# Prologue loads re-ordered, weight splits spread over the first steps, router products inside the first y product, last pair by halves

**Profile.** The page is one execution under the profiler, slowest core; times in us unless marked ns, Lnnn a source line. Parts: engine busy times, 40 slices in busy tenths (PEclk is TensorE's granted clock), DMA queues, the critical chain, the costliest instruction groups (busy, mean ns, idle before and its releaser), DMA issues.

```text
span 372.6 us, 7900 instructions
## 1 busy us (share of the span) xinstructions
PE 352.9 (95%) x2805; PEld 321.0 (86%) x2805; DVE 228.2 (61%) x601; ACT 83.5 (22%) x165; POOL 112.3 (30%) x84
## 2 busy tenths in 40 slices
PE   7784999989999999999999999999999999999996
PEld 6673976978889999998989899998989899999884
DVE  3477568795556748475556657484656567483542
ACT  4230407030130304022121304021221304030210
POOL 3812042413424240422424241413324242401110
PEclk9596999999999999999999999999999999999999
DMA  8639341331514233141514243242515141402202
GB/s 311 266 96 330 88 111 17 122 64 64 115 51 124 41 110 74 70 114 70 120 42 133 30 131 60 75 101 73 118 44 143 45 129 34 97 16 75 41 28 84
DMA packets 34862, 35.91 MB, mean 96 GB/s; under 512 B 8440, under 2 KB 26912, under 8 KB 34848
## 3 DMA queue, kind: packets, MB, share of 16 engines
q1 hardware_dynamic: 32976, 30.68, 31.1%
q10 hardware_dynamic: 1872, 5.05, 3.7%
HBM read 17.73 MB, written 9.46 MB: 73 GB/s over the span
## 4 chain that ended last, share of the span: by engine, by line
PE 83%; DVE 7%; DMA 6%; issue 2%; SPq 1%; ACT 0%; DVEq 0%
PE ps_c L1063 15%; PE ps_z L1148 8%; PE ps_z L1153 8%; PE ps_z L1149 7%; PE ps_y L1007 7%; PE ps_z L1120 7%; PE ps_z L1121 7%; PE ps_z L1129 6%; PE ps_y L1046 6%; PE ps_s L1023 3%; DMA xg<-x_sb 3%; DMA wk<-in_pair_w 3%; PE ps_s L1034 2%; PE ps_z L1103 2%; PE ps_t L1137 2%
## 5 line engine op out<-in xcount | busy, mean ns | idle before, releaser
L484 POOL TENSOR_TENSOR c_lo<-c_sb,c_hi 128x1024 fp32r<-128x1024 f32 x15 | 37.0, 2465 | 136.7 <-ACT c_hi L608 136.7
L1063 PE MATMUL ps_c<-toep_sb,xg 128*128 128x128 f32 x512 | 65.4, 282 | 4.3 <-DMA xg<-x_sb 4.2
L1063 PEld LDWEIGHTS ps_c<-toep_sb,xg 128*128 128x128 f32 x512 | 61.2, 196 | 5.7 <-DMA xg<-x_sb 3.8
L470 POOL TENSOR_TENSOR kT<-yT,qk 128x512 f32<-128x512 f32 x32 | 32.7, 1042 | 98.7 <-DVE yT L734 98.7
L1120 PE MATMUL ps_z<-a_hi,c_hi 128*128 128x264 f32 x224 | 60.0, 300 | 0.0
L878 DVE TENSOR_TENSOR o_sb<-ps_z,x_sb 128x512 f32<-128x512 f32 x32 | 22.0, 691 | 58.2 <-PE ps_z L1153 58.2
L1121 PE MATMUL ps_z<-a_lo,c_hi 128*128 128x264 f32 x224 | 56.6, 284 | 0.0
L1148 PE MATMUL ps_z<-b_hi,zt_hi 128*128 128x512 f32 x120 | 47.9, 399 | 2.5 <-DVE b_lo L721 1.7
L1149 PE MATMUL ps_z<-b_lo,zt_hi 128*128 128x512 f32 x120 | 47.1, 392 | 0.0
L1121 PEld LDWEIGHTS ps_z<-a_lo,c_hi 128*128 128x128 f32 x224 | 42.3, 189 | 0.0
L1120 PEld LDWEIGHTS ps_z<-a_hi,c_hi 128*128 128x128 f32 x224 | 42.3, 189 | 0.1
(11 more groups left out here) (155 smaller groups left out, 551.6 us busy)
## 6 DMA issues: line engine op xcount, KB each, us to landing
x_sb<-in_x SPq DMA_DIRECT2D x16, 512.0 KB, 3.6
out<-o_sb SPq DMA_DIRECT2D x32, 256.0 KB, 2.1
xg<-x_sb SPq DMA_DIRECT2D x124, 64.5 KB, 2.5
a_raw<-in_a_t ACTq DMA_DIRECT2D x4, 528.0 KB, 7.3
b_raw<-in_b_t ACTq DMA_DIRECT2D x4, 512.0 KB, 8.1
bias_bc<-bias_d SPq DMA_DIRECT2D x15, 128.0 KB, 2.9
wk<-in_pair_w SPq DMA_DIRECT2D x1, 512.0 KB, 9.9
toep_sb<-in_toep ACTq DMA_DIRECT2D x1, 512.0 KB, 4.2
```

The source lines that it names most:

```text
L470: nc.gpsimd.tensor_tensor(kT[:, tiles], yT[:, tiles], qk[:, tiles].unsqueeze(2).to_broadcast([P, 4, P]), ALU.mult).then_inc(k_rdy, 1)
L484: nc.gpsimd.tensor_tensor(c_lo[:], c_sb[:], c_hi[:].bitcast(F32), ALU.subtract).then_inc(clo_rdy, 1)
L1063: last = nc.tensor.matmul(ps_c[j][:, g * P:(g + 1) * P], xg[:, j, g, k:k + M], toep_sb[:, g, k, :], start=(k == 0), stop=(k == 1))
```

**Timings so far.**

- median of 3 runs: 374.68 us (374.63 to 375.05)
- profiled execution, its own time: 374.31 us
- its span in the profile: 372.6 us
- PE busy: 352.9 us (95%)
- DVE, ACT, POOL busy: 228.2, 83.5, 112.3 us
- PE busy in 0-10, 10-20, 20-30, 30-40 us: 7.48, 7.18, 7.81, 6.29 us
- granted TensorE clock in these stretches: 0.88, 0.61, 1.00, 0.66
- PE busy in 100-120 us: 19.79 us
- PE's longest wait for the masked attention tile (`attnT`), first 60 us: 0.9 us

**Task.**

```python
# 1. a per-sample 64x64 channel mix from a small network on cond
h = gelu(cond @ W0 + b0); h = gelu(h @ W1 + b1); att = softmax(h @ W2 + b2)      # (32, 8)
y = einsum('boi,bih->boh', einsum('bk,koi->boi', att, weight), x) + (att @ bias_k)[:, :, None]
# 2. sigmoid attention over the 64 rows, 4 heads, causal, signed weights bind q, k and v
s = einsum('bhtd,bhsd->bhts', y * q_bind, y * k_bind) * 256 ** -0.5
x = x + einsum('bhts,bhsd->bhtd', where(causal, sigmoid(4 * s), 0), y * v_bind)
# 3. grouped 9-tap convolution along 1024 (64 channels, 4 groups) plus context and bias
c = conv1d(x, weight9, groups=4, pad=4) + (cond @ c_weight.T)[:, :, None] + side
# 4. routed low-rank layer: 64 experts of rank 8, the best 16 of each row
g = softmax over the top 16 of (c @ Wq.T) @ keys.T, scattered to 64 experts
x = x + ((c @ A.T) * repeat(g, 8)) @ B.T * 2
```

**Modification.**

- The first form of `wk0` is loaded right behind `pp`, then x of pair 0, then `pm`, then the second form. The four loads of `a_raw` move from the start of ScalarE's queue to the end of its prologue, behind `toep_sb`. The loads of `b_raw` move from the first step to the second, behind the regrouping DMAs. x of the third pair is loaded ahead of the store of `agg_n`.
- PE's products on `ones` go from 8 to 5.
- The first pair's mixing weights are summed for all 128 partitions in one reduction, and then copied in two blocks.
- `bias_mask` of the first two steps stands ahead of `y_out`; the splits `a_high`, `a_low`, `b_low` have other places in the first steps.
- The first pair's two small router products stand in its step's `y_product`, no more in `z_first(0)`.
- `attn_x` takes its 12 products in another order.
- For the last pair, transposes, split and output product go by halves in two PSUM banks, and the last 512 output columns are computed, added and stored in two halves of 256.

```diff
-WARM = 8
+WARM = 5
@@ sync, prologue
             sp.dma_start(pp[:], pack_p).then_inc(pp_in, 16)
+            sp.dma_start(wk0[:, 0].rearrange("p s k -> p (s k)"), pair_w[:, 0:S * NK]).then_inc(wk0_in, 16)
+            load_pair((0, 0))
             sp.dma_start(pm[:], pack_m).then_inc(pm_in, 16)
-            load_pair((0, 0))
-            sp.dma_start(wk0[:].rearrange("p f s k -> p (f s k)"), pair_w).then_inc(wk0_in, 16)
+            sp.dma_start(wk0[:, 1].rearrange("p s k -> p (s k)"), pair_w[:, S * NK:2 * S * NK]).then_inc(wk0_in, 16)
             load_pair((0, 1))
@@ sync, step
                     agg_pair(1, wn_sb, wn_in)
+                    load_pair(nxt)
                     agg_store(1, agg_n)
...
-                if nxt is not None:
                     load_weights(nxt)
+                if nxt is not None and not is_first(c):
                     load_pair(nxt)
@@ sync, end
-            store((last, 1), 1)
+            for c in range(2):
+                sp.wait_ge(o_rdy, PAIRS * 2 + c)
+                sp.dma_start(out[(PAIRS - 1) * P:PAIRS * P, 512 + c * 256:768 + c * 256],
+                             o_sb[:, 1, c * 256:(c + 1) * 256]).then_inc(o_out[1], 16)
@@ scalar, prologue
-            a_load(0)
-            a_load(1)
-            a_load(2)
...
-            a_load(3)
...
             act.dma_start(toep_sb[:], toep).then_inc(toep_in, 16)
+            for i in range(PIECES):
+                a_load(i)
@@ scalar, step
                 if is_first(a):
-                    a_high(0)
-                    a_high(1)
                     agg_out(0, 0)
                 if is_first(c):
                     regroup_second(c)
+                    for i in range(PIECES):
+                        b_load(i)
...
                 if is_first(a):
                     agg_out(1, 0)
-                    for i in range(PIECES):
-                        b_load(i)
                     agg_out(1, 1)
+                    a_high(0)
                 if is_first(c):
+                    a_high(1)
                     a_high(2)
                     a_high(3)
-                if f is not None:
+                if is_last(f):
+                    zt_high_last(f)
+                elif f is not None:
                     zt_high(f)
@@ vector, pair_weights
+                nc.vector.reduce_sum(wkc[:, form], wk_prod[form], AX.X).then_inc(wkc_rdy, 1)
+                dve.wait_ge(wkc_rdy, form + 1)
                 for lo in (0, S):
-                    nc.vector.reduce_sum(dst[0][lo:lo + S, lo:lo + S], wk_prod[form][lo:lo + S],
-                                         AX.X).then_inc(done, 1)
+                    nc.vector.tensor_copy(dst[0][lo:lo + S, lo:lo + S], wkc[lo:lo + S, form]).then_inc(done, 1)
@@ vector, step
+                if a is not None and f is None:
+                    bias_mask(a, 0)
+                    bias_mask(a, 1)
                 if a is not None:
                     y_out(a)
+                if is_second(f):
+                    b_low(1)
+                    b_low(2)
...
-                elif a is not None:
-                    bias_mask(a, 0)
-                    bias_mask(a, 1)
                 if is_last(f):
                     final((f[0], 0), 1)
+                if a is not None:
+                    masked(a)
                 if is_second(a):
                     a_low(0)
-                    a_low(1)
-                if a is not None:
-                    masked(a)
...
                 if is_second(f):
-                    b_low(2)
                     b_low(3)
...
                     attn_out(a)
+                if is_second(a):
+                    a_low(1)
                 if is_first(f):
                     a_low(2)
                     a_low(3)
-                    b_low(0)
-                    b_low(1)
                 if f is not None:
                     final(f, 0)
+                if is_first(f):
+                    b_low(0)
@@ tensor, y_product
                     last.then_inc(y_mm, 1)
+                    if routed is not None and j == 0:
+                        query_turn(routed)
+                    if routed is not None and j == 1:
+                        route_product(routed)
@@ tensor, attn_x
-                for h in range(H):
-                    for i, (w, m) in enumerate(((m_hi, x_hi[par]), (m_hi, x_lo[par]),
-                                                (m_lo, x_hi[par]))):
-                        if h == 0 and i == 2:
-                            wait(pe, mlo_rdy, n * 2 + 2)
+                passes = ((m_hi, x_hi[par]), (m_hi, x_lo[par]), (m_lo, x_hi[par]))
+                for h, i in ((0, 0), (0, 1), (2, 0), (2, 1), (0, 2), (1, 0), (1, 1), (1, 2),
+                             (2, 2), (3, 0), (3, 1), (3, 2)):
+                    if (h, i) == (0, 2):
+                        wait(pe, mlo_rdy, n * 2 + 2)
@@ tensor, z_first
-                    if part == 0 and q == ROUTER_AT[0]:
-                        query_turn((0, 0))
-                    if part == 0 and q == ROUTER_AT[1]:
-                        route_product((0, 0))
@@ tensor, last pair
+            def out_last(pair, j):
+                n = number(pair)
+                pe.wait_ge(o_rdy, n * 2 - 1 + j)
+                width = 512 // (j + 1)
+                for c in range(j + 1):
+                    bank = (ps_z[j], ps_c[0])[c][:, 0:width]
+                    cols = slice(j * 512 + c * width, j * 512 + (c + 1) * width)
+                    for k in range(NT):
+                        pe.wait_ge(zhi_rdy, n + 1 + k // 2)
+                        nc.tensor.matmul(bank, zt_hi[:, k, :], b_hi[:, k, cols], start=(k == 0), stop=False)
+                        nc.tensor.matmul(bank, zt_hi[:, k, :], b_lo[:, k, cols], start=False, stop=False)
+                    for k in range(NT):
+                        pe.wait_ge(zlo_rdy, n + k // 2)
+                        last = nc.tensor.matmul(bank, zt_lo[:, k, :], b_hi[:, k, cols],
+                                                start=False, stop=(k == NT - 1))
+                    last.then_inc(o_mm, 1)
```

More of the change, by code:

```diff
@@ L144, in adaln_attn_ffn_kernel @@
         r_sb = sb("r_sb", [P, H, HD])
+        wkc = sb("wkc", [P, 2, S])
         xg = sb("xg", [P, 2, G, XW])
@@ L184, in adaln_attn_ffn_kernel @@
         zeros = sem("zeros")
+        wkc_rdy = sem("wkc_rdy")
         wk0_in = sem("wk0_in")
@@ L410, in _ @@
             step(None, None, (last, 1))
-            store((last, 1), 1)
+            for c in range(2):
+                sp.wait_ge(o_rdy, PAIRS * 2 + c)
+                sp.dma_start(out[(PAIRS - 1) * P:PAIRS * P, 512 + c * 256:768 + c * 256],
+                             o_sb[:, 1, c * 256:(c + 1) * 256]).then_inc(o_out[1], 16)
             sp.wait_ge(o_out[0], PAIRS * 16)
-            sp.wait_ge(o_out[1], PAIRS * 16)
+            sp.wait_ge(o_out[1], PAIRS * 16 + 16)
         @block.gpsimd
@@ L602, in zt_high, with zt_high_last @@
                                      ACT.Copy).then_inc(zhi_rdy, 1)
+            def zt_high_last(pair):
+                n = number(pair)
+                for k in range(2):
+                    act.wait_ge(t_mm, n + 1 + k)
+                    act.wait_ge(o_mm, n * 2)
+                    nc.scalar.activation(zt_hi[:, 2 * k:2 * k + 2].rearrange("p a b -> p (a b)"),
+                                         (ps_t, ps_s)[k][:, 0:2 * P], ACT.Copy).then_inc(zhi_rdy, 1)
             def conv_high(pair):
@@ L846, in zt_low, with zt_low_last @@
                                         ALU.subtract).then_inc(zlo_rdy, 1)
+            def zt_low_last(pair):
+                n = number(pair)
+                for k in range(2):
+                    dve.wait_ge(zhi_rdy, n + 1 + k)
+                    dve.wait_ge(o_mm, n * 2)
+                    nc.vector.tensor_tensor(zt_lo[:, 2 * k:2 * k + 2], (ps_t, ps_s)[k][:, 0:2 * P]
+                                            .rearrange("p (a b) -> p a b", a=2),
+                                            zt_hi[:, 2 * k:2 * k + 2].bitcast(F32),
+                                            ALU.subtract).then_inc(zlo_rdy, 1)
             def attn_out(pair):
@@ L886, in step @@
                     residual(c)
+                if is_first(a):
+                    dve.wait_ge(const_step, 11)
+                    dve.wait_ge(bias0_rdy, 1)
+                if is_second(a):
+                    dve.wait_ge(bias_in[1], 16)
+                if a is not None and f is None:
+                    bias_mask(a, 0)
+                    bias_mask(a, 1)
                 if a is not None:
                     y_out(a)
+                if is_second(f):
+                    b_low(1)
+                    b_low(2)
                 if is_first(a):
+                    dve.wait_ge(wk0_in, 32)
                     pair_weights(1, wn_sb, wn0_rdy)
-                    dve.wait_ge(const_step, 11)
                 if f is not None:
                     router(a, f)
-                elif a is not None:
-                    bias_mask(a, 0)
```

(66 more changed lines are left out.)

**Forecast.** PE, busy 95% of the span, was taken to bound the kernel. Savings of 1.0 + 2.4 + 0.3 + 2.9 + 0.9 + 1.0 + 0.8 = 9.3 us gave 365.4 us, between 361.8 and 369.2.

**Effect.** Slower: a run takes 0.81% more time than it did.

| | before | after |
|---|---|---|
| median of 5 runs | 374.68 us | 377.87 us (376.5 to 378.1) |
| ratio after / before, 95% interval | | 1.0081 [1.0063, 1.0098] |
| profiled execution, its own time | 374.31 us | 377.99 us |
| its span | 372.6 us | 376.3 us |
| PE busy | 352.9 us | 355.6 us |

What follows compares the result with a forecast made beforehand.

Steps and rivals of the forecast that it cites:

- 1.0 us from three fewer warming products: Start of the chain on cond: 3 fewer products on ones give 1.3 us, of which 1.0 was counted.
- 2.4 us from the wait for the first pair's mixing weights: First y product: its 2.4 us wait should go with the load's first half at the head, but no more.
- 0.3 us from the single reduction and earlier masks: First pair's attention chain: single reduction and earlier masks shorten it by about 0.3 us.
- 2.9 us from the wait for the regrouping: First convolution: regrouping without loads of B lands in about 3 us, removing a 3.3 us wait; minus 0.4 for masks.
- 0.9 us from a higher clock in the first convolution: 16 products after the regrouping wait, 3.55 us at clock 0.66: less idling brings back 0.9 of at most 1.8.
- 1.0 us from router and splits: Small waits up to 80 us: earlier router and respread splits take perhaps 1.0 us of them.
- 0.8 us at the end: End of the kernel: split by halves halves the final 0.69 us add and the last store's length, 0.8 us.
- The way to end slower: Second pair's z product: A loaded 10 us later and its squeezed splits hold up PE, about 376 us; slower 0.03.

**Why the prediction was wrong.**

The forecast was 365.4 us and faster, between 361.8 and 369.2; the kernel took 377.87 us. Nearly every wait that the forecast wanted gone did go. Two loads that the re-ordering pushed back, and that the forecast didn't price, cost more.

**The main cause.** The small transfers and short operations of the first 50 us now meet bulk work at two places. First, 2 MB of B are loaded while PE needs two 16 KB loads of the second pair's mixing weights: these take 8.39 us, PE waits 4.5 us, and 16 convolution products behind the wait take 3.41 instead of 1.78 us. With these loads back in their old place the kernel took 374.27 us (3.6 less), and behind the product that needs the mixing weights 375.03 us (2.8 less); in both, up to 1.0 us of the gain is the prologue's, where GpSimd's split of x happened to hit another operation. Second, `pm` is loaded behind 0.77 MB more of other data and lands at 8.3 us, and the late softmax runs into GpSimd's split of x. With `pm` in front again the kernel took 374.96 us (2.9 less). With both edits it took 371.6 us, 0.7% under the kernel before (ratio 0.9931 [0.9907, 0.9954]). So undoing the two takes away the whole loss of 3.2 us, and shows a gain of 3 us that they hid.

**1.0 us from three fewer warming products.** They end at 3.57 us, not 4.62, and the first weights are waited for, as said. But the products behind them are slower: the two weight loads of the first one take 0.50 us, against 0.30 before. The second Gelu starts at 5.18 us, against 5.58: 0.4 us, by the traces; no run had the old number with the rest of the change. Why they are slower stays open: the granted clock reads 1.00 there in both traces.

**2.4 us from the wait for the first pair's mixing weights.** The wait for the weights themselves went, as forecast. (The 1.6 MB that the forecast put ahead of their 512 KB load is `a_raw` on ScalarE's queue; on their own queue 1.06 MB stood ahead.) But the y product started 1.6 us later, not 2.4 us or more earlier. The step that failed is "with its first half at the head this wait should go, but no more than it": it looked only at what moved ahead. `pm` moved back, past 256 KB and 512 KB, and both the softmax and a PE product wait for it, 2.3 and 2.5 us. And one operation on 32x8 elements, 0.22 us before, took 2.40 us beside `x_lo`, GpSimd's split of x. Holding `x_lo` back, with `pm` still late, started the first y product at 13.82 instead of 15.93 us and took the kernel to 375.51 us. The Trainium skill has the rule, in "SBUF — State Buffer", section "Who interferes with whom": VectorE and GpSimd share a pair of ports under an exclusive lock, which a VectorE `tensor_scalar` or copy can need, and the loser blocks until the other instruction ends. The trace agrees: the stretched operation, a `tensor_scalar`, ended 0.02 us behind `x_lo`, with `pm` in front it was the copies of the mixing weights (2.31 us instead of 0.49), and with `x_lo` out of the way no softmax operation was stretched. By the recorded starts VectorE was first here, by 0.04 us, so they don't tell who gets the ports.

**0.3 us from the single reduction and earlier masks.** About right: multiplying, summing and copying the first mixing weights took 1.9 us instead of 2.1, and from the end of the first y product to the first m product it is 3.6 us instead of 3.9.

**2.9 us from the wait for the regrouping.** Right for that wait: without B beside it its transfers landed in 2.9 and 2.6 us (medians on the two queues; 6.4 and 7.2 before, 3 forecast), the wait fell from 3.3 us to nothing and the convolution started 1.7 us earlier, in spite of the later prologue. The 0.4 us taken off for the earlier masks were 0.7: PE waits 2.4 us for the second pair's `kT`, which GpSimd works out from y, and 1.7 before. Wrong was the silent premise that the loads of B, once taken from here, would stand where nobody waits. They met the 16 KB loads of `wn_sb` instead. Placed behind the product that needs these, they made the third pair's y product wait 2.5 us; with `pm` in front and B a step later again, they made the second pair's convolution wait 4.91 us. "DMA: Bandwidth & Descriptors" of the Trainium skill, section "Queues, rings and completion order", says that a DMA engine takes turns between its queues, a packet at a time. The trace goes with it as far as it reaches: while the small loads wait, there are packets of both queues in each 2 us, but the queue with B has 83 to 85% of the engines' time and the other 3 to 24% (34 to 38 us).

**0.9 us from a higher clock in the first convolution.** The first half did gain a little (3.10 us for its 16 products, 3.55 before), but the half behind the wait lost 1.6 us (3.41 against 1.78), as the clock granted in 40 to 50 us was 0.70, against 1.00 before. Where the wait was gone, that half took 1.95 us in the timeline, as before, where the changed kernel has 3.62.

**1.0 us from router and splits.** Hardly there: between the third pair's y product (+4.9 us) and the fifth m product (+4.6 us) 0.3 us come back. PE's wait for `b_lo`, up to 110 us, fell from 1.7 to 0.6 us, but those for the masked attention and for `xg` rose, from 1.5 to 1.9 and from 0.9 to 1.2 us.

**0.8 us at the end.** As forecast: from the last pair's first transpose to the end 10.5 us before, 9.7 after.

**The way to end slower** that the forecast named, PE held at the second pair's z product by late splits of A, didn't happen: A was loaded 14 us later, not 10, and still no wait of PE for `a_lo` stands in the trace. That the time came out near its 376 us is chance. It was the right kind of danger in the wrong place.

Not settled: x of the third pair now goes ahead of the store of `agg_n` on SyncE's queue. What share of the lost time that has, and what the new order inside `attn_x` gives by itself, wasn't tried.

**What to carry to other kernels.**

When a load is moved up, list what it moves back, and price each of those by its own first reader. Here 2 MB had no free place among the small round trips: in each of the four places tried something waited 2.5 to 4.9 us. Ask of every stretch which small transfer is waited for there, before moving the bulk into it. And when a chain of short VectorE operations shifts in time, look at what GpSimd does in the new place.

**What the runs showed of the hardware.**

- One VectorE operation on 32x8 float32 elements took 2.40 us instead of 0.22 beside a GpSimd subtraction of 2.34 us. Which operation is hit depends on hundredths of a microsecond: in the changed kernel the short one began 0.04 us before GpSimd's and was stretched; in the runs with `pm` late and the loads of B moved it began 0.06 us before and took 0.22 us, and the next-but-one was hit, on 32x128 elements, with 1.73 instead of 0.27 us.
- Two 16 KB transfers between SBUF tiles took 8.39 us to the end of the second, beside 2 MB of loads on the other queue. The 16 KB reads from DRAM that follow took up to 7.3 us with B beside them, in the two runs that load B behind `m_out` of the second step, and 1.9 to 2.1 us in the kernel before.
- SyncE's queue alone moved 1.31 MB in 4 to 8 us (327 GB/s) and had 97% of the engines' time, where before two queues moved 1.64 MB (411 GB/s). The pieces differ in size, so this doesn't show what one queue can do at most. All six loads on it, 2.1 MB, were in by 10 us.
